# Two sets of places for the one-hot tiles of a graph's adjacency, chosen by the parity of the unit

### Which function is being tuned?

```python
x = x + _L0_gnn_ref(_layernorm(x), node_type_3, edge_index, edge_type_3, ...)
x = x + _L0_ffn_ref(_layernorm(x)[None], ...)[0]
x = x + _L1_gnn_ref(_layernorm(x), edge_index, L1_gnn_W, L1_gnn_b)
x = x + _L1_ffn_ref(_layernorm(x)[None], ...)[0]

def rgcn_conv(h, src, dst, edge_type, w_rel, w_root, bias):
    xw = jnp.einsum('nd,rde->rne', h, w_rel)
    msg = xw[edge_type, src]
    onehot = jax.nn.one_hot(edge_type, NUM_REL, dtype=h.dtype)
    count = jax.ops.segment_sum(onehot, dst, num_segments=num_nodes)
    inv = jnp.where(count > 0, 1.0 / jnp.maximum(count, 1.0), 0.0)
    msg = msg * inv[dst, edge_type][:, None]
    agg = jax.ops.segment_sum(msg, dst, num_segments=num_nodes)
    return agg + h @ w_root + bias
```

### What was edited?

The two one-hot buffers get a leading dimension SETS = 2, so there are six places each; the set is chosen by t % 2. The initial credit on onehot_free rises from 3 to 6, while VectorE's wait value keeps its form. Both engines now address the buffers through a value that depends on t, in VectorE's two outputs and in both operands of TensorE's matmuls, where before these addresses were fixed. The sorted node numbers are read through a view split into units: the address depends on t alone, and u is a fixed offset. oh_dst moves to memory behind adj.

```diff
+SETS = 2
@@ buffers
-        oh_dst = sb("oh_dst", [128, UNIT, HALF + 1], F16, onehot)
-        oh_src = sb("oh_src", [128, UNIT, TP + 1], F16, onehot)
+        sorted_units = sorted_f[:, :, :].rearrange("p q (t u) -> p q t u", u=UNIT)
         zeros = sb("zeros", [128, 512], F16, onehot)
         type_rel = sb("type_rel", [64, 2 * NREL, 448], F16, onehot)
+        oh_src = sb("oh_src", [128, SETS, UNIT, TP + 1], F16, onehot)
...
         adj_all = sb("adj", [128, NBUCKET * N + 4], F16, y)
+        oh_dst = sb("oh_dst", [128, SETS, UNIT, HALF + 1], F16, y)
@@ VectorE
                 e = UNIT * t + u
+                half, unit = bass.ds(t % SETS, 1), bass.ds(t, 1)
                 dve.wait_ge(sem("onehot_free"), e + 1)
-                dve.tensor_scalar(oh_src[:, u, 0:TP], iota_n[:, :TP], sorted_f[:, 1, bass.ds(e, 1)], None, ALU.is_equal)
-                dve.tensor_scalar(oh_dst[:, u, 0:HALF], iota_n[:, c0:c0 + HALF], sorted_f[:, 0, bass.ds(e, 1)],
+                dve.tensor_scalar(oh_src[:, half, u, 0:TP], iota_n[:, :TP], sorted_units[:, 1, unit, u:u + 1], None, ALU.is_equal)
+                dve.tensor_scalar(oh_dst[:, half, u, 0:HALF], iota_n[:, c0:c0 + HALF], sorted_units[:, 0, unit, u:u + 1],
                                   None, ALU.is_equal).then_inc(sem("onehot_ready"), 1)
@@ TensorE
-            pe.nop().then_inc(sem("onehot_free"), UNIT)
+            pe.nop().then_inc(sem("onehot_free"), SETS * UNIT)
...
                             for c, (c0, w) in enumerate(BANKS2):
-                                ins = pe.matmul(ps[:TP, 2 * q + c, :w], oh_src[:, v, 0:TP], oh_dst[:, v, c0:c0 + w],
+                                half = bass.ds(t % SETS, 1)
+                                ins = pe.matmul(ps[:TP, 2 * q + c, :w], oh_src[:, half, v, 0:TP], oh_dst[:, half, v, c0:c0 + w],
                                                 start=False, stop=False, skip_group_check=True)
```

### Where does the old version spend its time?

The page is one execution under the profiler, slowest core; times in us unless marked ns, Lnnn a source line. Parts: engine busy times, 40 slices in busy tenths (PEclk is TensorE's granted clock), DMA queues, the critical chain, the costliest instruction groups (busy, mean ns, idle before and its releaser), DMA issues. The chain is left out here.

```text
span 3585.8 us, 64058 instructions
## 1 busy us (share of the span) xinstructions
PE 3037.7 (85%) x22054; PEld 2253.8 (63%) x22055; DVE 1873.4 (52%) x4343; ACT 813.0 (23%) x1558; POOL 425.1 (12%) x246
## 2 busy tenths in 40 slices
PE   6999998889999999999995484797888887865786
PEld 4655554457788888888884462475665676553564
DVE  7777757741121111211116655576787778786342
ACT  1011101110010000110000242112653565341453
POOL 0000010000001010111104521221000000002222
PEclk8999999999999999999997597898888998875898
DMA  4111221012100000000002364110000000003675
GB/s 93 47 41 57 66 76 47 0 26 63 42 16 31 16 29 14 18 27 27 27 0 56 108 198 138 53 52 22 1 14 14 14 1 14 14 27 105 176 191 125
DMA packets 78307, 186.70 MB, mean 52 GB/s; under 512 B 9081, under 2 KB 48880, under 8 KB 75085
## 3 DMA queue, kind: packets, MB, share of 16 engines
q1 hardware_dynamic: 55186, 100.69, 9.0%
q10 hardware_dynamic: 13074, 48.44, 4.9%
q0 software_dynamic: 9888, 35.49, 4.2%
HBM read 138.31 MB, written 50.10 MB: 53 GB/s over the span
## 5 line engine op out<-in xcount | busy, mean ns | idle before, releaser
L1612 PE MATMUL ps<-whi,hT_hi 128*125 128x384 f16 (+1 forms) x1700 | 570.3, 335 | 10.0 <-DVE v_parts L1425 5.1
L1613 PE MATMUL ps<-wlo,hT_hi 128*125 128x384 f16 (+1 forms) x1700 | 569.6, 335 | 0.0
L1614 PE MATMUL ps<-whi,hT_lo 128*125 128x384 f16 (+1 forms) x1700 | 569.4, 335 | 0.0
L1736 PE MATMUL ps<-y_hi,adj 125*125 125x384 f16 (+1 forms) x1500 | 495.9, 332 | 0.0
L1737 PE MATMUL ps<-y_lo,adj 125*125 125x384 f16 (+1 forms) x1500 | 495.8, 332 | 0.0
L1133 DVE SCALAR_TENSOR_TENSOR acc<-ps,inv_cnt,acc 125x384 f32 (+1 forms) x180 | 115.2, 640 | 498.3 <-PE ps L1737 498.3
L488 POOL CAST whi<-wraw 128x2304 f16<-128x2304 f32 (+3 forms) x31 | 56.6, 1827 | 2016.7 <-PE ps L1614 1477.6
L1612 PEld LDWEIGHTS ps<-whi,hT_hi 128*125 (+1 forms) x1700 | 233.5, 137 | 71.6 <-issue 9.1
L1613 PEld LDWEIGHTS ps<-wlo,hT_hi 128*125 (+1 forms) x1700 | 233.8, 138 | 57.5 <-issue 0.2
L1614 PEld LDWEIGHTS ps<-whi,hT_lo 128*125 (+1 forms) x1700 | 233.3, 137 | 57.6
L1737 PEld LDWEIGHTS ps<-y_lo,adj 125*125 x1500 | 205.6, 137 | 46.3
(11 more groups left out here) (320 smaller groups left out, 6325.4 us busy)
## 6 DMA issues: line engine op xcount, KB each, us to landing
wraw<-in_rel SPq DMA_DIRECT2D x12, 1344.0 KB, 6.2
wraw<-in_wi SPq DMA_DIRECT2D x8, 1152.0 KB, 5.6
w_raw<-in_wo SPq DMA_DIRECT2D x8, 1152.0 KB
wraw<-in_w SPq DMA_DIRECT2D x8, 1152.0 KB, 5.8
w_raw<-in_w SPq DMA_DIRECT2D x8, 1152.0 KB
wraw<-in_rel SPq DMA_DIRECT2D x6, 1152.0 KB, 5.5
token_rows<-packed_rows SPq DMA_DIRECT2D x20, 336.0 KB
early_products<-early_hi ACTq DMA_DIRECT2D x6, 980.0 KB
```

The lines of the kernel that those rows point to most:

```text
L1612: pe.matmul(p, xh, wh, start=first, stop=False)
L1613: pe.matmul(p, xh, wl, start=False, stop=False)
L1614: return pe.matmul(p, xl, wh, start=False, stop=last)
L1736: pe.matmul(ps[:TP, 2 + u, 0:Oc], x, ys_hi[:TP, s, 0:Oc], start=(s == 0), stop=False)
```

### What were the times without the change?

| | before |
|---|---|
| median of 3 runs | 3586.98 us (3583.08 to 3588.05) |
| the profiled execution | 3587.62 us, span 3585.8 us |
| busy, TensorE matmul / VectorE / ScalarE | 3037.7 / 1873.4 / 813.0 us |
| one-hot matmuls (L1768) | 720, from 538.9 to 760.4 us |
| oh_src on VectorE (L1151) | 360, median 255 ns |
| oh_dst on VectorE (L1152) | 360, median 380 ns |

### Faster or slower?

Run time went up by 0.76%.

The changed kernel takes 3614.22 us (3611.35 to 3615.33, 4 runs), beside 3587.28 us for the kernel before (3583.08 to 3588.05, 4 runs). The ratio is 1.0076, 95% interval 1.0059 to 1.0094: slower by 27 us.

The account below looks back on a forecast made before the run. The prediction took VectorE, idle 0.63 us at each of 60 half-bucket boundaries, to bound the one-hot stage. Saving about 0.4 us each, net of address work, gives 24 us and 3563 us, with 3546 to 3590 holding it 8 times in 10.

Parts of the forecast that it names:

- VectorE sets the pace and TensorE is not the limit: One-hot stage, 538 to 760 us: VectorE paces each half bucket; TensorE waits for oh_dst, 83.4 us over 280 times.
- the price of the addresses: More address computations per unit on VectorE and TensorE would take a part, leaving about 0.4 of 0.63 us saved.
- the hidden boundary: With six places VectorE's sequencer does the half-bucket boundary while VectorE still works: about 0.4 us saved, 60 times, 24 us.
- The slower way that the prediction named: Registers for t's parity reworked per operation: tiles 0.55 us, not 0.46, 36 us over 360 tiles, near 3600 us; slower 0.15.
- 37.8 us of idle VectorE read as the wait for a place: VectorE's 0.63 us idle at each of 60 boundaries, read as its sequencer waiting for TensorE to finish the tile three before.
- the mark of a wait: Next half bucket starts 1.33 us after the last oh_src at half clock, 1.17 us at full clock: read as waiting.
- The wait that the prediction described: At a half bucket's last tile, VectorE's sequencer waits for TensorE's tile three before, then reaches loop end and bound load.
- more places do let VectorE run ahead: With six places the wait is satisfied long before, so VectorE's sequencer can run ahead through the boundary.
- VectorE's work of 2.73 us the floor: With six places a half bucket is bounded by VectorE's six tiles, 6 x 0.455 = 2.73 us; TensorE needs less.

### Why was the prediction wrong?

**The main cause.** Forecast were 3563 us, 24 us less than before; the kernel took 3614.22 us, 27 us more. The places now depend on the loop's t, so the sequencers of both engines must work the addresses out in registers ahead of the operations, one after another. VectorE's sequencer had almost no time to spare, and on TensorE the new work is more than the slack it had. On VectorE the register instruction ahead of each one-hot operation grew from 57 to 93 ns (oh_src) and from 53 to 88 ns (oh_dst); the oh_src instruction that is first in its unit takes 142 to 168 ns, and another of 40 ns finds the parity. By the start times in the trace, its register work for a half bucket of six tiles goes from 3.33 us (3.45 us less 0.12 us of waiting) to 4.02 us, and half buckets come 4.02 us apart in place of 3.45. TensorE got six fused register instructions per unit (median 66 ns) and one for the parity, and needs 4.1 us per half bucket by itself: the copies of finished half buckets come 4.13 us apart (median). 60 half buckets times 0.57 us is 34 us; the stage grew by 31.1 us, the kernel by 27 us.

**Two engines, one price.** With the address work on VectorE alone the kernel took 3612.66 us, on TensorE alone 3617.84 us, with both 3614.22 us, against 3587 us without. The two prices don't add, since the engines work side by side; either one is enough, and taking back one of them would have gained nothing.

**The point that VectorE sets the pace and TensorE is not the limit: half right.** Before the change TensorE's weight loads did wait 83.4 us for tiles, and VectorE's register work filled 3.33 of the 3.45 us. But in a kernel that takes both units of a half bucket in one pass of the loop, with three places, that work is only 3.04 us, and half buckets still came 3.46 us apart: VectorE then waited ahead of the fourth tile (0.30 us, median) until TensorE, after its own pause between half buckets, had freed the first one's place. So two limits lay side by side, VectorE's register work and the round through three places. After the change TensorE's weight loads waited 66.0 us for their own sequencer.

**The step that failed first: the price of the addresses.** The prediction let the added address work take only a part of the hidden boundary, so that 0.4 of 0.63 us stayed saved, 24 us in all. No row stood behind that term. The work measured 0.69 us per half bucket, 41 us in all. What little room there was could be seen before: the views by line show every register instruction with its nanoseconds, and with the boundary they already filled 3.33 of the 3.45 us of a half bucket. The slower way that the prediction named, registers worked out again for each operation, 0.1 us more per tile and 3600 us in the end, had the price nearly right: 0.69 us for six tiles is 0.115 us each. It fell short because it took off about 24 us for a hidden boundary, where some 9 us were to be had (below). Nor does the price show as longer tiles: a tile's register work, 0.35 us before and 0.42 us after, still fits under the 0.46 us at which tiles follow each other, so the added time gathers in stops ahead of each unit (0.22 us) and at the boundary (0.90 us in place of 0.63).

**The second: 37.8 us of idle VectorE read as the wait for a place.** From a half bucket's last fused oh_src instruction to the next one's first there are 1.31 us in the kernel before, and the same 1.31 us in the two kernels that take six tiles in a pass, with three places and with six: loop end, load of the bound (305 ns), 190 ns of registers for it, and more. In the kernel before, the sequencer's instructions from the load up to the oh_src that starts at 581.93 are:

```profile
L1158 DVEq TENSOR_LOAD <-tstart_i x1: 305/305/305, 581.0 to 581.0; - x1
L1158 DVEq FUSED_REGOPS  x1: 190/190/190, 581.4 to 581.4; - x1
L1158 DVEq SEQ_ASSERT  x1: 23/23/23, 581.6 to 581.6; - x1
L1159 DVEq MOVE  x1: 36/36/36, 581.6 to 581.6; - x1
L1159 DVEq FUSED_REGOPS  x1: 63/63/63, 581.7 to 581.7; - x1
L1151 DVEq FUSED_REGOPS  x1: 57/57/57, 581.8 to 581.8; - x1
```

The same own work explains why the next half bucket came 1.33 us after the last oh_src at half clock and 1.17 us at full clock, which the prediction took for the mark of a wait: at full clock the sequencer is 0.19 us ahead of that oh_src, at half clock 0.05 us. The releaser in brackets was no proof: "PE ps" stands there in the changed kernel as well, where six places leave nothing to wait for, and for 17.5 us in the kernel with six fixed places. Real waiting for a place, the gap ahead of the fused oh_src instructions beyond its usual 48 ns, is 10.7 us in the whole stage before and 1.7 us after. The wait that the prediction described, ahead of a half bucket's last tile, is there, but it is 0.10 us (median) and not 0.63. By this count the change could free about 9 us, against 41 us (60 times 0.69) of register work added on VectorE; the difference, 32 us, is close to the 31.1 us of the stage.

**What was right: more places do let VectorE run ahead, under another condition.** With the bound load taken off VectorE (3569.86 us, places and addresses as before) its stop moved from the boundary to the fourth tile of the next half bucket, where the first one's place is still taken, and half buckets stayed 3.43 us apart. And with both engines taking six tiles in a pass of the loop, all addresses fixed, the kernel took 3579.82 us with three places and 3553.38 us with six. The freedom is worth 26 us where it costs no registers. Nor is VectorE's work of 2.73 us the floor: even with six fixed places half buckets come 3.04 us apart, the sum of the register work with one pass (five tiles of 0.346 us on the sequencer and 1.31 us for the last with the boundary).

**Why a queue ahead of the engine doesn't help.** In the kernel with six fixed places part of the boundary is hidden (idle 0.21 us in place of 0.63), and there VectorE's sequencer is ahead of its engine by 0.61 us at the most, less than two tiles. In the changed kernel it is never more than 0.15 us ahead of an oh_src, since the sequencer is itself the slower of the two. The Trainium skill, page "Advanced Engine Details and Errata", section "Engine Queue Depths", gives 8 as the depth of VectorE's queue. By an estimate from that figure, four tiles of two operations could lie ready; that kernel comes nowhere near it. The Trainium skill, page "Advanced Engine Details and Errata", section "Control Flow Timing", gives about 108 ns for a compare-and-branch. In the changed kernel it takes 50 to 73 ns on VectorE and 76 to 241 ns on TensorE (median 142), so for both the measurement decides.

**What stays open.** Behind the stage the profiles differ by up to 18 us (2807.9 to 2826.3), with no pattern by edit. The clock has a part in it as it seems: the three profiles with a mean granted clock of 0.908 took 2807.9 to 2819.5 us there, the three at 0.903 and 0.904 took 2817.6 to 2826.3 us. What sets the rest was not tried. Nor was VectorE's added work split between its output and its read addresses.

### What carries over to other kernels?

An index that depends on a loop's variable was not free here: the operations that use it cost the sequencer more register time ahead of them, and in loops of operations of 0.2 to 0.4 us that can be the limit while every engine looks partly idle. Sum the register instructions of an iteration, with the gaps between them, and compare the sum with the iteration's time. Where the trip count allows, prefer places that are fixed by unrolling (26 us gained here over three places in the same loop) to places chosen by the parity of t (27 us lost). And look at the sequencer's own instructions ahead of an operation before idle time is called a wait for the releaser that the profile names.

### What was not expected of the hardware?

The register instructions of one sequencer run strictly one after another with some 35 to 50 ns between two of them on VectorE: from the load at 581.0 to the next one-hot operation at 581.93 six instructions of together 674 ns take 0.9 us. And a fused register instruction has no fixed cost: on one line it takes 93 ns, and up to 168 ns where it is the first in its unit.
